# Row sums taken one image later, the first image in halves, the last chunk by banks, and joined loads in a gated grid convolution

### What is the reference?

```python
def _L0_conv_ref(x, w_fc1, w_fc2, gcn_w, gcn_b):
    ...
    y = x.mean(axis=(2, 3))
    y = jax.nn.sigmoid(jax.nn.relu(y @ w_fc1.T) @ w_fc2.T)
    xg = x * y[:, :, None, None]
    src, dst = _grid_edges(h, w)      # down, right and self
    deg = jax.ops.segment_sum(ones, dst, num_segments=n)
    dinv = jnp.where(deg > 0, jax.lax.rsqrt(deg), 0.0)
    norm = dinv[src] * dinv[dst]
    xw = xf @ gcn_w
    msg = xw[:, src, :] * norm[None, :, None]
    agg = jax.vmap(lambda m: jax.ops.segment_sum(m, dst, num_segments=n))(msg)
    out = agg + gcn_b
...
x = x + _L0_conv_ref(_gn(x), ...)
```

### What was edited?

1. Row sums: VectorE takes the last row of image t + 1 and the first of image t + 2 right after `add_up_and_left(t + 1)`, where it took those of t + 2 and t + 3 after `take_var(t + 1)`.
2. Head: image 0 is loaded in halves of thirds (the first 4 rows by themselves), and VectorE adds and sums each half as it comes (three more columns of sums). The shift of image 1 and the bias of image 0 are mixed later.
3. The left neighbours of a top third are added in three pieces (12, 3 and 16 rows) where there were two (15 and 16).
4. Thirds 1 and 2 of an image come in one transfer of 3 MB from image 4 on.
5. Last image: chunk 1 is taken before x is added into the ring, and the last chunk is taken and stored bank by bank, its stores issued by SyncE.

```diff
+    FIRST = 4 * W
...
+    EXTRA = 3
+    SECOND = -EXTRA
+
+    def extra(t):
+        return EXTRA if t == 0 else 0
...
         def wait_x(engine, t, j):
-            engine.wait_ge(x_in[t % SLOTS][j], 16 * (t // SLOTS + 1))
+            if t == 0:
+                wait_first_half(engine, j)
+            n = j if t < SLOTS else min(j, 1)
+            engine.wait_ge(x_in[t % SLOTS][n], 16 * (t // SLOTS + 1))
...
-            def load(t, j):
+            def load(t, j, count=1):
+
                 if t >= SLOTS:
-                    sp.wait_ge(out_stored[j], 16 * (t - SLOTS + 1))
-                sp.dma_start(x_third(t, j, 0, TPIX),
-                             x_dram[t, :, j * TPIX:(j + 1) * TPIX]).then_inc(x_in[t % SLOTS][j], 16)
-
-            FIRST = TPIX // 2
+                    for k in range(j, j + count):
+                        sp.wait_ge(out_stored[k], 16 * (t - SLOTS + 1))
+                sp.dma_start(x_third(t, j, 0, count * TPIX),
+                             x_dram[t, :, j * TPIX:(j + count) * TPIX]).then_inc(x_in[t % SLOTS][j], 16)
+
             sp.dma_start(x_third(0, 0, 0, FIRST), x_dram[0, :, 0:FIRST]).then_inc(first_rows_in, 16)
-            sp.dma_start(x_third(0, 0, FIRST, TPIX - FIRST), x_dram[0, :, FIRST:TPIX]).then_inc(x_in[0][0], 16)
-            load(0, 1)
-            load(0, 2)
+            sp.dma_start(x_third(0, 0, FIRST, HPIX - FIRST), x_dram[0, :, FIRST:HPIX]).then_inc(first_half_in[0], 16)
+            sp.dma_start(x_third(0, 0, HPIX, HPIX), x_dram[0, :, HPIX:TPIX]).then_inc(x_in[0][0], 16)
+            for j in range(1, THIRDS):
+                at = j * TPIX
+                sp.dma_start(x_third(0, j, 0, HPIX), x_dram[0, :, at:at + HPIX]).then_inc(first_half_in[j], 16)
+                sp.dma_start(x_third(0, j, HPIX, HPIX), x_dram[0, :, at + HPIX:at + TPIX]).then_inc(x_in[0][j], 16)
             sp.dma_start(params[:, :], params_dram).then_inc(params_in, 16)
-            for n in range(THIRDS, IMAGES * THIRDS):
-                load(n // THIRDS, n % THIRDS)
+            for t in range(1, SLOTS):
+                for j in range(THIRDS):
+                    load(t, j)
+            for t in range(SLOTS, IMAGES):
+                load(t, 0)
+                load(t, 1, 2)
+            for b in range(BANKS):
+                sp.wait_ge(last_banks_taken, b + 1)
+                at = PIX - CPIX + b * BANK
+                sp.dma_start(out_dram[LAST, :, at:at + BANK], x_third(LAST, 0, at, BANK)).then_inc(last_banks_stored, 16)
...
-            def store(t, j, parts=1):
-                n = TPIX // parts
-                for part in range(parts):
-                    qs = third_at(t, j)
-                    for q in qs if parts == 1 else qs[part:part + 1]:
-                        wait_taken(act, t, q)
-                    if t and part == 0:
-                        act.wait_ge(out_stored[j], 16 * t)
-                    at = j * TPIX + part * n
-                    act.dma_start(out_dram[t, :, at:at + n], x_third(t, 0, at, n)).then_inc(out_stored[j], 16)
+            def store(t, j):
+                for q in third_at(t, j):
+                    wait_taken(act, t, q)
+                if t:
+                    act.wait_ge(out_stored[j], 16 * t)
+                at = j * TPIX
+                act.dma_start(out_dram[t, :, at:at + TPIX], x_third(t, 0, at, TPIX)).then_inc(out_stored[j], 16)
+
+            def store_last(q):
+
+                wait_taken(act, LAST, q)
+                if q == 6:
+                    act.wait_ge(out_stored[2], 16 * LAST)
+                act.dma_start(out_dram[LAST, :, q * CPIX:(q + 1) * CPIX], x_chunk(LAST, q)).then_inc(out_stored[2], 16)
...
-            take_shift(1)
             seed(0, 0)
             take_hidden(0)
             exp_gate(0)
             act.wait_ge(params_in, 16)
             scale_weights(0)
+            take_shift(1)
...
-                    store(t, 2, PER_THIRD)
+                    store_last(6)
+                    store_last(7)
...
+            def add_first(j, half):
+
+                if j:
+                    wait_x(dve, 0, j - 1)
+                if half:
+                    wait_x(dve, 0, j)
+                else:
+                    wait_first_half(dve, j)
+                at = W if (j, half) == (0, 0) else half * HPIX
+                n = (half + 1) * HPIX - at
+                here, up, left = x_third(0, j, at, n), x_third(0, j, at - W, n), x_third(0, j, at - 1, n)
+                nc.vector.scalar_tensor_tensor(out=s_third(0, j, at, n), in0=up if j == 2 else here, scalar=1.0,
+                                               in1=left if j == 2 else up, op0=ALU.mult, op1=ALU.add,
+                                               accum_out=stat(0, SECOND + j if half else T0 + j)).then_inc(
+                                                   rest_summed if j else first_summed, 1)
...
+            def take_last_bank(b):
+                q = CHUNKS - 1
+                dve.wait_ge(last_banks_mixed, b + 1)
+                cells = slice(b * BANK, (b + 1) * BANK)
+                x = x_chunk(LAST, q)[:, cells]
+                nc.vector.scalar_tensor_tensor(out=x, in0=ps_chunk(q)[:, cells], scalar=of(bias, LAST), in1=x,
+                                               op0=ALU.add, op1=ALU.add).then_inc(last_banks_taken, 1)
...
-            TOP_ROWS = TROWS // 2
+            MIDDLE, END = 13, TROWS // 2
 
             def start_top(t):
-                add_left(t, 0, 1, TOP_ROWS - 1)
+                add_left(t, 0, 1, MIDDLE - 1)
+
+            def middle_top(t):
+                add_left(t, 0, MIDDLE, END - MIDDLE)
 
             def end_top(t):
-                add_left(t, 0, TOP_ROWS, TROWS - TOP_ROWS)
+                add_left(t, 0, END, TROWS - END)
 
             sum_first_row(0)
-            add_up(0, 0)
-            add_up(0, 1)
-            add_up_and_left(0)
+            for j in range(THIRDS):
+                add_first(j, 0)
+                add_first(j, 1)
             sum_last_row(0)
             start_top(0)
             take_var(0)
-            sum_first_row(1)
             take_dev(0)
             refine_rstd(0)
+            sum_first_row(1)
+            middle_top(0)
             end_top(0)
             dve.wait_ge(params_in, 16)
             scale_gate(0)
@@ -597,15 +666,13 @@
             for t in range(LAST):
                 add_left(t, 1, 0, TROWS)
                 take(t, 1)
-                if t == 0:
-                    sum_rows(1)
                 add_up(t + 1, 1)
                 add_up_and_left(t + 1)
+                sum_rows(t + 1)
                 take(t, 4)
                 start_top(t + 1)
                 take_var(t + 1)
-                if t + 2 < IMAGES:
-                    sum_rows(t + 2)
+                middle_top(t + 1)
                 take_dev(t + 1)
                 refine_rstd(t + 1)
                 end_top(t + 1)
@@ -614,21 +681,26 @@
                 if t + 2 < IMAGES:
                     add_up(t + 2, 0)
             add_left(LAST, 1, 0, TROWS)
+            take(LAST, 1)
             add_x_in_last()
-            for q in range(CHUNKS):
+            for q in range(2, CHUNKS - 1):
                 if kind(LAST, q) == ADDED:
                     take(LAST, q)
+            for b in range(BANKS):
+                take_last_bank(b)
...
-            mix_shift(1)
             pe.wait_ge(params_in, 16)
             mix_hidden(0)
             mix_gate(0)
-            mix_bias(0)
+            mix_shift(1)
             for t in range(IMAGES):
                 after = {}
+                if t == 0:
+                    after[0, 1, 1] = lambda: mix_bias(0)
...
+                    if (t, q) == (LAST, CHUNKS - 1):
+                        last.then_inc(last_banks_mixed, 1)
+                    elif b == BANKS - 1:
                         last.then_inc(chunk_mixed, 1)
```

More of the change, by code:

```diff
@@ L86, in gated_grid_gcn @@
         mean_mix = sb("mean_mix", [CH, CH])
-        stats = sb("stats", [CH, IMAGES * STATS])
-        means_junk = sb("means_junk", [CH, SUMS])
-        dev_junk = sb("dev_junk", [CH, SUMS])
+        stats = sb("stats", [CH, EXTRA + IMAGES * STATS])
+        means_junk = sb("means_junk", [CH, EXTRA + SUMS])
+        dev_junk = sb("dev_junk", [CH, EXTRA + SUMS])
         squares_junk = sb("squares_junk", [CH, HALVES + 1])
@@ L119, in gated_grid_gcn @@
         first_rows_in = sem("first_rows_in")
+        first_half_in = [sem(f"first_half_in{j}") for j in range(THIRDS)]
         x_in = [[sem(f"x_in{n}_{j}") for j in range(THIRDS)] for n in range(SLOTS)]
@@ L158, in gated_grid_gcn @@
         dve_took = sem("dve_took")
+        last_banks_mixed = sem("last_banks_mixed")
+        last_banks_taken = sem("last_banks_taken")
+        last_banks_stored = sem("last_banks_stored")
         def x_third(t, j, first, n):
@@ L166, in x_rows, with wait_first_half @@
             return x_third(t, 0, row * W, n * W).rearrange("p (r w) -> p r w", w=W)
+        def wait_first_half(engine, j):
+            if j == 0:
```

(70 more changed lines are left out.)

### What did one profiled run look like?

The page is one execution under the profiler, slowest core; times in us unless marked ns, Lnnn a source line. Parts: engine busy times, 40 slices in busy tenths (PEclk is TensorE's granted clock), DMA queues, the critical chain, the costliest instruction groups (busy, mean ns, idle before and its releaser), DMA issues.

```text
span 739.5 us, 7857 instructions
## 1 busy us (share of the span) xinstructions
PE 705.4 (95%) x1788; PEld 315.6 (43%) x1788; DVE 699.3 (95%) x748; ACT 658.2 (89%) x1022; POOL 417.0 (56%) x549
## 2 busy tenths in 40 slices
PE   2899999999999999999999999999998999999995
PEld 0444444444444444444444444444444444444442
DVE  5899999999999999999999999999999999999994
ACT  6799999999999998999999889899898998999971
POOL 2617765456765555665545665446654556654570
PEclk8699999999999999999999999999999999999999
DMA  9999999999999999999999999999999999999657
GB/s 371 427 413 430 429 428 429 427 431 429 429 429 427 424 429 421 431 425 423 420 417 427 430 412 415 422 422 426 429 400 419 413 408 430 427 423 419 258 209 303
DMA packets 28414, 302.84 MB, mean 410 GB/s; under 512 B 3152, under 2 KB 3280, under 8 KB 4048
## 3 DMA queue, kind: packets, MB, share of 16 engines
q1 hardware_dynamic: 14112, 151.26, 49.3%
q10 hardware_dynamic: 14256, 151.07, 48.1%
HBM read 151.32 MB, written 150.99 MB: 409 GB/s over the span
## 4 chain that ended last, share of the span: by engine, by line
PE 54%; DMA 37%; ACT 3%; DVE 2%; issue 2%; ACTq 0%; SPq 0%; DVEq 0%
PE ps L679 39%; DMA out<-x_slots 20%; DMA x_slots<-in_x 17%; PE ps L684 13%; ACT x_slots L298 2%; PE ps_gate L650 1%; ACT junk L246 1%; PE ps_mean L641 1%; PE ps_gate L660 0%; DVE s_ring L515 0%; PE ps_gate L655 0%; DVE s_ring L506 0%; ACT ps L293 0%; DVE x_slots L528 0%; DVE pooled L557 0%
## 5 line engine op out<-in xcount | busy, mean ns | idle before, releaser
L679 PE MATMUL ps<-s_ring,w_scaled 128*128 128x512 f32 x1152 | 545.9, 602 | 0.5 <-issue 0.4
L679 PEld LDWEIGHTS ps<-s_ring,w_scaled 128*128 128x128 f32 x1152 | 212.6, 191 | 233.4 <-issue 233.3
L246 ACT ACTIVATE junk<-x_slots,shift 128x1536 bf16<-128x1536 f32 x192 | 300.3, 1564 | 4.5 <-DMA x_slots<-in_x 1.1
L298 ACT ACTIVATE x_slots<-ps,bias 128x1024 f32<-128x1024 f32 x189 | 208.2, 1102 | 16.8 <-PE ps L679 9.8
L506 DVE TENSOR_TENSOR s_ring<-s_ring,x_slots 128x1425 f32<-128x1425 f32 (+2 forms) x96 | 215.3, 2242 | 0.0
L495 DVE SCALAR_TENSOR_TENSOR s_ring<-x_slots 128x2976 f32<-128x2976 f32 x64 | 211.3, 3301 | 2.9 <-DMA x_slots<-in_x 2.1
L684 PE MATMUL ps<-x_slots,w_plus_eye 128*128 128x512 f32 x372 | 192.5, 599 | 0.0
L433 POOL TENSOR_TENSOR s_ring<-s_ring,edge 128x64 f32<-128x64 f32 x32 | 13.4, 418 | 223.8 <-DVE s_ring L506 223.8
L528 DVE SCALAR_TENSOR_TENSOR x_slots<-ps,bias,x_slots 128x1024 f32<-128x1024 f32 x99 | 126.4, 1278 | 4.8 <-PE ps L679 4.8
L379 POOL TENSOR_TENSOR stats<-x_slots 128x1 f32<-128x1 f32 x32 | 103.3, 3227 | 8.6 <-DMA x_slots<-in_x 8.6
L515 DVE SCALAR_TENSOR_TENSOR s_ring<-x_slots 128x3072 f32<-128x3072 f32 x32 | 107.3, 3355 | 0.8 <-PE ps L679 0.4
(11 more groups left out here) (53 smaller groups left out, 333.9 us busy)
## 6 DMA issues: line engine op xcount, KB each, us to landing
x_slots<-in_x SPq DMA_DIRECT2D x95, 1536.0 KB, 12.1
out<-x_slots ACTq DMA_DIRECT2D x95, 1536.0 KB, 14.5
x_slots<-in_x SPq DMA_DIRECT2D x2, 768.0 KB, 5.3
out<-x_slots ACTq DMA_DIRECT2D x3, 512.0 KB, 5.4
params<-in_params SPq DMA_DIRECT2D x1, 256.5 KB, 12.4
mean_mix<-in_mean_mix ACTq DMA_DIRECT2D x1, 64.0 KB, 4.8
```

Source lines behind the costliest of these rows:

```text
L246: nc.scalar.activation(junk[:, :], x_third(t, 0, h * HPIX, HPIX), ACT.Square, bias=of(shift, t), accum_out=stat(t, SQUARES + h)).then_inc( ...
L298: nc.scalar.activation(x_chunk(t, q), ps_chunk(q), ACT.Identity, bias=of(bias, t)).then_inc(act_took, 1)
L679: last = nc.tensor.matmul(bank, w_scaled[t % 2][:, :], s_third(t, j, pixel, BANK), start=how != SEEDED, stop=how != MIXED, skip_group_chec ...
```

### How fast was the old version?

| | before |
|---|---|
| median of 3 runs | 740.45 us (739.31 to 742.12) |
| time of the profiled execution | 741.38 us |
| span of the profiled execution | 739.5 us |
| TensorE (matmul) busy | 705.4 us, 95% |
| VectorE busy | 699.3 us, 95% |
| ScalarE busy | 658.2 us, 89% |
| GpSimd busy | 417.0 us, 56% |
| moved by DMA | 302.84 MB, 410 GB/s over the span |
| granted TensorE clock, mean | 0.987 of 2.4 GHz |

### What was expected?

TensorE was taken to be full until about 250 us, then idle behind VectorE's wait for a load. The sum was 740.45 - 8.2 (body) - 1.5 (head) - 1.3 (tail) + 1 (costs), about 730.5 us, range 727 to 737.

### What happened to the run time?

Faster: a run takes 0.96% less time than it did.

The changed kernel takes 733.45 us (median of 4 runs, 733.21 to 733.82) against 740.42 us (4 runs, 739.31 to 742.12). The ratio is 0.9904, with a 95% interval of 0.9885 to 0.9924: 7.0 us faster. The profiled execution took 733.82 us, with a span of 732.0 us.

What follows compares the result with a forecast made beforehand.

Steps and rivals of the forecast that it cites:

- the first step: Body: asking for the row sums' load about 14 us later as seen by the load removes nearly all 8.2 us of TensorE idling.
- The body's net gain: Body, all images: 8.2 us of TensorE idle time removed, less 1 us charged for two costs, 7.2 us.
- The DMA's shortfall and one more VectorE instruction: Body: DMA at 427 GB/s slowly eats the freed lead, VectorE gets one more instruction per image; 1 us charged for both.
- the lead of 14 us: Body: the load gets 14 us more time before the row sum; the DMA's shortfall eats an estimated 5 of these.
- The left add in three pieces: Body, VectorE: one more instruction per image, a cost of about 0.1 us, with 0.5 us free in 50.
- The head: Start: adding by halves leaves about 1.7 us behind the last landing; 1.5 us gained at the first chunk.
- The tail: Last image: the last take of 1.28 us halves and its store shrinks; 1.3 us gained, including the wait of chunk 3.
- The joined load: Body: third 1 lands only with third 2, so its add waits; 0.5 us per image, 14 us, giving 744.5 us.

### Why was the prediction right, and where it was not?

Forecast were 730.5 us (727 to 737) and a kernel faster by over 0.5%; measured were 733.45 us and 0.96% faster. The direction and the main cause were right, the size was 10 us where 7.0 were measured, and the terms behind it were partly luck, as the steps below show.

**The main cause: VectorE no longer waits for a load at the row sums.** This was the first step, and it holds. In the kernel before VectorE sat 10.3 us at the two-row sum, and TensorE 8.2 us at the gate product behind it; both waits are gone from the trace after. With the row sums moved alone the kernel took 734.64 us against 740.49 us, 5.9 us of the 7.0 us. With only the row sums put back, the changed kernel took 767.75 us: its loads of a first third, issued behind the joined ones, land 18.3 us after their issue (12.1 us in the kernel before), too late for them there.

**The body's net gain came out as forecast by two errors that cancel.** The prediction put 8.2 us less 1 us of costs on it, 7.2 us; from image 1 to image 31 the change won 7.0 us. But at 21.80 us per image, the pace of the changed kernel's first 18, the kernel before had lost 12.5 us on this stretch, not 8.2 us, and the changed kernel gave 5.6 us of them back. That the two nearly cancel is luck. Which waits made the 4.3 us beyond the 8.2 us was not separated.

**The DMA's shortfall and one more VectorE instruction were charged with 1 us together; the shortfall alone took 5.6 us, so this term was mis-sized.** The prediction said that the DMA's 427 GB/s is a little less than TensorE wants, and that the lead of 14 us would last. An image moves 302.84 MB / 32 = 9.46 MB, which in 21.80 us is 434 GB/s. The lead that counted was another one: before each store ScalarE waits for the same third's store of one image before, so the stores may lag by no more than one image. From about image 20 on they land 19 to 23 us after issue, ScalarE's queue stands (7.9 us in 9 waits), and images are 22.27 us long where they were 21.80. The 12 images to the end lose 12 x (22.27 - 21.80) = 5.6 us. With two sets of store semaphores, so that a store waits only for that of two images before, the median is 729.38 us: this one limit is worth about 4 us. In the profiled execution of that kernel, its fastest with 726.64 us, the same images are 21.84 us long.

The Trainium skill bears on this twice. Its page "DMA: Bandwidth & Descriptors", section "Why a DMA increments its semaphore by 16 and not by 1", says that a wait on a semaphore shared by two transfers in flight can pass before the first has landed, and advises "One semaphore per in-flight slot, not one per stream." The kernel has one for each stream of thirds and stays safe by never having two stores of it in flight. No run here has a wait that passes too early; what the runs show is the price of staying safe in this way, 733.45 us against 729.38 us with two sets.

The same page, section "Where 436 GB/s comes from", puts a ceiling of 435 GB/s on the side of SBUF and of about 358 GB/s per core on HBM's side, half of the 716 GB/s of a stack that two cores share, and says that the latter binds for transfers between HBM and SBUF. This kernel runs on one core, and its windows, with 427 GB/s of loads and stores together, lie under the first and above the second; the measurement decides.

**The left add in three pieces was charged as a cost; it is a gain.** The prediction saw one more instruction of VectorE per image, 0.1 us. But the middle piece fills the time in which VectorE waits for ScalarE's first guess of the root, and the piece ahead of the variance became shorter. In the kernel before the row sum had filled that time: with the row sums moved alone VectorE waits there 10.6 us in 29 images, and in the kernels with the pieces that wait is gone. Row sums alone gave images of 22.05 us, row sums with the pieces 21.81 us, over the first 18 images 4.4 us; after the stores' limit 2.9 us of it are left in the medians (734.64 and 731.74 us). The step failed in its sign. How much is the filled time and how much the shorter first piece was not separated.

**The head was counted as 1.5 us of the end; at the end it was worth nothing that can be seen.** In the profiles image 1 begins 1.54 us earlier (at 47.82 instead of 49.36 us), which matches the forecast by luck: 0.57 us come from the earlier first chunk, the rest from fewer products of 0.88 us, and the kernel with the head of before, moved row sums and three pieces had that rate too and began image 1 at 48.42 us. That kernel reached the last image at 707.30 us, the changed one at 707.40 us. A limit that binds in clock time, as the lag of stores does, can swallow what was won ahead of it; that it did so here is argued, since no run had the new head alone. The step that added the head to the sum failed.

**The tail was counted as a gain of 1.3 us; in the profiles it lost 1.0 us.** From the last bias product (the small product with which the last image begins) to the end it takes 24.6 us instead of 23.6 us, though executions with the old tail range from 22.2 to 23.6 us. The last take did halve, but chunk 2 has to wait for the 3.35 us in which x is added into the ring, so that TensorE idles for 0.78 and 0.99 us. With x added first its products ended 2.0 us earlier, and the median moved by 0.2 us only: at the end the DMA still works off stores at about 395 GB/s. So in that kernel the last take was not what ended last; the stores were. How much of the lost 1.0 us is the order and how much the stores was not separated.

**The joined load, named as the strongest way to a slower kernel, did not bind.** With thirds 1 and 2 loaded in two transfers again the changed kernel took 0.9874 of the time before, within the scatter of its own 0.9904. The run with the row sums put back, 767.75 us, shows a place where late loads bind.

### What carries over to other kernels?

Before the gain from a removed wait is written down, look for the next wait on the same resource, and ask how much lag each of the waits allows: here a shortfall of about 1.5% in DMA rate (427 GB/s where 434 were wanted) was harmless until the lag had grown to one image, and then took back 5.6 us in 12 images. Gains ahead of such a limit (a faster head) need not add to gains behind it. And before an instruction is moved away, look at what wait it fills: here 0.4 us per image opened behind it, until another piece of work took its place. A semaphore that keeps stores in order can be such a limit; a second set of them lifted it here, for about 4 us.

### What did the runs show that was not expected?

- Loads and stores together held 423 to 430 GB/s in the changed kernel's windows of 50 us from 200 to 650 us.
- In the changed kernel the granted clock reads 1.00 (2.4 GHz) in the window from 20 to 25 us, while the first four products of 128 x 512 take 0.88 us each; from 27.8 us on six take 2.82 us. In the kernel before, the window from 20 to 25 us reads 0.50 (1.2 GHz) with products as slow. So in these traces the durations, and not this column alone, tell at what rate the products ran.
- GpSimd's subtraction of one column takes as long as the VectorE instruction beside it: 3.36 us beside an add of 3.36 us before, and 1.77 us beside an add of 1.76 us after.
- Moving one small sum of 0.35 us to its old place made the changed kernel 34 us slower. The joined loads, behind which the loads of a first third land 18.3 instead of 12.1 us after issue, are the likely reason, though no run had them apart with the sum at its old place.
